# Picking embedding rows as an upper part and two bytes, with the conversions moved between engines

## The diff under test

Tables are no longer cut by subtraction. TensorE takes the upper 16 bits of a word as bf16 into one PSUM bank, and the two lower bytes, made bf16 by ScalarE (one of them times 256), into a second bank; ScalarE copies that sum out as an integer and VectorE joins both banks with a bitwise OR. The matmuls stay twelve for each place. Row numbers of the next block are spread at places 0 and 2 instead of 0 and 4. ScalarE issues the loads of tables 1 and 3. Matmuls on zeros are put ahead of and between TensorE's first tasks, and ten instead of six before the second layer. SyncE issues the copies of a stack's high parts before it waits for the low part. At the end, one copy of statistics is done before the last chunk's sums, and a wait of ScalarE is moved forward. Cut to its core:

```diff
@@ -31,6 +32,8 @@
 SPREAD_SLOTS = 2
+SPREAD_AT = (0, 2)
@@ -259,13 +262,11 @@
         spare_mlp = mlpW[:].rearrange("p g a m -> p (g a m)")[0:VP]
-        spare_ev = EV[:, 6:9, :, :].rearrange("p j s b -> p (j s b)")[0:VP, WP:]
         spare_hl = HL[:].rearrange("p j s k b -> p (j s k b)")
...
         tables = [spare_mlp[:, k * TABLE:(k + 1) * TABLE] for k in range(NB)]
-        rests = [spare_mlp[:, (NB + k) * TABLE:(NB + k + 1) * TABLE] for k in range(PART_SLOTS)]
-        lows_at = (NB + PART_SLOTS) * TABLE
-        lows = [spare_mlp[:, lows_at:lows_at + TABLE // 2].bitcast(BF16), spare_ev[:, 0:TABLE // 2].bitcast(BF16)]
+        lower = [spare_mlp[:, (NB + k) * TABLE:(NB + k + 1) * TABLE].bitcast(BF16).rearrange("p (two n) -> p two n", two=2)
+                 for k in range(PART_SLOTS)]
         hots = [spare_hl[0:VP, k * HOT // 2:(k + 1) * HOT // 2].bitcast(BF16) for k in range(HOT_SLOTS)]
@@ -277,6 +278,10 @@
+        def byte_of(words, k):
+            return words.bitcast(U8).rearrange("p (n four) -> p n four", four=4)[:, :, k]
         act1 = HL[:, 0, 0, :, :].bitcast(F32)
@@ -345,6 +350,15 @@
+        def table_rows(J):
+            first = J * FIELDS_PER_BLOCK * vocab
+            return emb[first:first + FIELDS_PER_BLOCK * vocab, :].rearrange(
+                "(f p k) e -> p f (k e)", f=FIELDS_PER_BLOCK, p=VP)
+        def table_places(J):
+            return tables[J].rearrange("p (f k) -> p f k", f=FIELDS_PER_BLOCK)
         mlp_groups = [range(c * NG // MLP_PIECES, (c + 1) * NG // MLP_PIECES) for c in range(MLP_PIECES)]
@@ -354,18 +368,13 @@
             def load_table(J):
-                first = J * FIELDS_PER_BLOCK * vocab
-                sp.dma_start(tables[J].rearrange("p (f k) -> p f k", f=FIELDS_PER_BLOCK),
-                             emb[first:first + FIELDS_PER_BLOCK * vocab, :].rearrange(
-                                 "(f p k) e -> p f (k e)", f=FIELDS_PER_BLOCK, p=VP)).then_inc(table_in[J], 16)
+                sp.dma_start(table_places(J), table_rows(J)).then_inc(table_in[J], 16)
...
             sp.dma_start(gate_down[:].rearrange("p j r -> p (j r)"), down).then_inc(down_in, 16)
-            load_table(1)
             sp.dma_start(w_low, pair_weights).then_inc(w_in, 16)
             sp.dma_start(up_raw, up).then_inc(up_in, 16)
-            for J in range(2, NB):
+            for J in (2, 4, 5):
                 load_table(J)
@@ -404,11 +413,13 @@
                 at, slot = field_at(i, n)
-                sp.wait_ge(lo_ready, n * NB + I + 1)
                 if at >= STACK_SLOTS:
...
                     sp.wait_ge(y_done, its_chunk * NG + last_of_field[before] + 1)
-                for q in range(4):
+                sp.wait_ge(hi_ready, n * NB + I + 1)
+                for q in (0, 2, 1, 3):
+                    if q == 1:
+                        sp.wait_ge(lo_ready, n * NB + I + 1)
                     sp.dma_start(stack[q * E:(q + 1) * E, slot, :, :].bitcast(F32),
@@ -503,7 +514,10 @@
             def gate_hidden(k, n):
-                pe.wait_ge(en_ready, n * NPAIR + k + 1)
+                if n == 0:
+                    pe.wait_ge(row_whole, 2 * (k + 1))
+                else:
+                    pe.wait_ge(en_ready, (n - 1) * NPAIR + k + 1)
                 if k == 0 and n >= 2:
@@ -562,12 +576,19 @@
                 elif kind == "rows":
-                    pe.wait_ge(en_ready, (n + 1) * NPAIR + k + 1)
+                    pe.wait_ge(en_ready, n * NPAIR + k + 1)
                 else:
...
+            def warm_up(times):
+                for _ in range(times):
+                    nc.tensor.matmul(Y[0][:, 0, :], a_stack[:, 0:PARTS], a_stack[:], start=True, stop=True)
+            pe.wait_ge(a_clear, 1)
+            warm_up(4)
             pe.wait_ge(ident_done, 1)
@@ -585,27 +606,33 @@
             def pick_rows(J):
-                slot = (J // 2) % 2
-                pe.wait_ge(parts_ready, J + 1)
-                if J == 4:
-                    pe.wait_ge(en_ready, 1)
-                parts = (upper(tables[J]), upper(rests[J % PART_SLOTS]), lows[J % PART_SLOTS])
+                upper_bank, lower_bank = Y[J % 2][:, 0, :], Y[J % 2][:, 1, :]
+                if J >= 2:
+                    pe.wait_ge(row_whole, J - 1)
+                pe.wait_ge(parts_ready, 2 * (J + 1))
+                parts = ((upper_bank, upper(tables[J]), True, True),
+                         (lower_bank, lower[J % PART_SLOTS][:, 0, :], True, False),
+                         (lower_bank, lower[J % PART_SLOTS][:, 1, :], False, True))
                 for k in range(PICK):
-                    if k % 4 == 0 and J + 1 < NB:
-                        spread_rows(2 * (J + 1) + k // 4)
+                    if k in SPREAD_AT and J + 1 < NB:
+                        spread_rows(2 * (J + 1) + SPREAD_AT.index(k))
                     pe.wait_ge(hot_ready, J * PICK + k + 1)
-                    for a, part in enumerate(parts):
+                    for bank, part, begins, ends in parts:
                         for r in range(FIELDS_PER_BLOCK):
                             at = (r * PICK + k) * E
-                            mm = nc.tensor.matmul(Y[slot][r * E:(r + 1) * E, J % 2, :], part[:, at:at + E],
+                            mm = nc.tensor.matmul(bank[r * E:(r + 1) * E, :], part[:, at:at + E],
                                                   hots[(J * PICK + k) % HOT_SLOTS][:, r * CB:(r + 1) * CB],
-                                                  start=(k == 0 and a == 0), stop=(k == PICK - 1 and a == len(parts) - 1))
+                                                  start=(k == 0 and begins), stop=(k == PICK - 1 and ends))
                     mm.then_inc(hot_used, 1)
+            warm_up(2)
             pe.wait_ge(pick_ready, 1)
...
             spread_rows(0)
+            warm_up(3)
             spread_rows(1)
+            warm_up(6)
             for k in range(NPAIR):
@@ -641,7 +668,7 @@
                 nc.tensor.matmul(Y[k][0:2 * M2, 0, :], bias2, ones, start=True, stop=False)
-            keep_awake(6)
+            keep_awake(10)
             for k in range(2):
@@ -655,6 +682,9 @@
         def _(act):
+            act.wait_ge(x_in, 16)
+            for J in (1, 3):
+                nc.scalar.dma_start(table_places(J), table_rows(J)).then_inc(table_in[J], 16)
             act.wait_ge(x_rows_done, 1)
@@ -666,11 +696,22 @@
+            def cut_table(J):
+                act.wait_ge(table_in[J], 16)
+                if J >= PART_SLOTS:
+                    act.wait_ge(hot_used, PICK * (J - PART_SLOTS + 1))
+                for to, (k, worth) in enumerate(((1, 256.0), (0, 1.0))):
+                    nc.scalar.activation(lower[J % PART_SLOTS][:, to, :], byte_of(tables[J], k), ACT.Copy, scale=worth
+                                         ).then_inc(parts_ready, 1)
+            def take_lower(J):
+                act.wait_ge(hot_used, PICK * (J + 1))
+                nc.scalar.copy(EV[:, ev_slot(J, 0), 0, :].bitcast(I32), Y[J % 2][:, 1, :]).then_inc(lower_taken, 1)
             def take_rows(k, slot, n):
-                if n == 0:
-                    act.wait_ge(hot_used, 2 * PICK * (k + 1))
-                else:
-                    act.wait_ge(t_done, (n - 1) * NPAIR + k + 1)
+                act.wait_ge(t_done, (n - 1) * NPAIR + k + 1)
                 for J in (2 * k, 2 * k + 1):
@@ -717,19 +758,24 @@
-            for J in range(NB):
-                if J == 2:
+            take_spread(0)
+            take_spread(1)
+            cut_table(0)
+            for J in range(1, NB):
+                if J == 1:
+                    cut_table(1)
+                take_spread(2 * J)
+                take_spread(2 * J + 1)
+                take_lower(J - 1)
+                if J + 1 < NB:
+                    cut_table(J + 1)
+                if J == 1:
                     act.wait_ge(w_in, 16)
                     nc.scalar.copy(w_high, w_low).then_inc(hi_w, 1)
+                if J == 3:
                     act.wait_ge(up_in, 16)
                     nc.scalar.copy(gate_up[:], up_raw).then_inc(hi_up, 1)
-                take_spread(2 * J)
-                take_spread(2 * J + 1)
-                if J == 3:
-                    take_rows(0, 0, 0)
-                if J == 5:
-                    take_rows(1, 1, 0)
-            take_rows(2, 0, 0)
+            take_lower(NB - 1)
             hidden(0)
@@ -788,23 +834,19 @@
-            def cut_table(J):
-                dve.wait_ge(table_in[J], 16)
-                if J >= PART_SLOTS:
-                    dve.wait_ge(hot_used, PICK * (J - PART_SLOTS + 1))
-                table, rest = tables[J], rests[J % PART_SLOTS]
-                nc.vector.tensor_tensor(rest, table, upper(table), ALU.subtract).then_inc(rest_done, 1)
-                dve.wait_ge(rest_done, J + 1)
-                nc.vector.tensor_tensor(lows[J % PART_SLOTS], rest, upper(rest), ALU.subtract).then_inc(parts_ready, 1)
-            cut_table(0)
+            def make_whole(J):
```

(20 more changed lines are left out.)

## The computation

```python
e = emb[x + OFFSETS]                               # (2048, 24, 32)
A = relu(relu(e.mean(axis=2) @ se_w1.T) @ se_w2.T) # a gate per field
v = e * A[:, :, None]
def _bilinear(t):                                  # for all 276 pairs of fields
    p = (einsum('bpe,pef->bpf', t[:, I_IDX], bl_W) + bl_b) * t[:, J_IDX]
    return p.reshape(B, -1)
h = bn_relu(concat([_bilinear(e), _bilinear(v)], axis=1) @ w1 + b1, g1, be1)
h = bn_relu(h @ w2 + b2, g2, be2)                  # batch norm over the 2048 samples
return sigmoid((h @ w3 + b3).squeeze(1))
```

## Baseline

| | |
|---|---|
| time, median of 3 runs | 556.38 us (554.96 to 560.16) |
| the profiled execution's own time | 554.1 us |
| its span in the profile | 552.3 us |
| busy in the span: PE, DVE, POOL, ACT | 509.2 us, 449.7 us, 289.3 us, 72.6 us |

### Profiler output for the unedited kernel

One profiled execution on the slowest core, in us unless ns is written; L12 is line 12 of the kernel. 1 busy time (PEld: TensorE's weight loads), 2 busy tenths in 40 slices (PEclk: granted clock), 3 DMA queues, 4 the chain that ended last, 5 costly groups with the idle time before them and its releaser, 6 DMA issues.

```text
span 552.3 us, 6952 instructions
## 1 busy us (share of the span) xinstructions
PE 509.2 (92%) x2506; PEld 215.1 (39%) x2506; DVE 449.7 (81%) x419; ACT 72.6 (13%) x83; POOL 289.3 (52%) x297
## 2 busy tenths in 40 slices
PE   3879739999989999999999899999999999999995
PEld 1323224344433344444434344444444444444442
DVE  4799748779869878878799697978898988999853
ACT  3422310010020011010110012010120200000004
POOL 6877777777777777777777777774000000000000
PEclk9989959999999999999999999999999999999998
DMA  6579969735555776185465944555548663647800
GB/s 144 151 164 206 213 184 275 197 86 141 128 136 128 185 173 157 33 203 118 109 150 126 215 120 113 121 125 127 129 104 196 144 139 74 141 101 163 192 17 1
DMA packets 49295, 77.70 MB, mean 141 GB/s; under 512 B 14514, under 2 KB 22122, under 8 KB 48110
## 3 DMA queue, kind: packets, MB, share of 16 engines
q1 hardware_dynamic: 40046, 72.53, 54.2%
q0 software_dynamic: 9216, 4.74, 5.5%
HBM read 14.30 MB, written 0.01 MB: 26 GB/s over the span
## 4 chain that ended last, share of the span: by engine, by line
PE 73%; DVE 8%; SPq 8%; DMA 7%; ACT 2%; issue 1%; DVEq 0%; ACTq 0%
PE sums L546 41%; PE Y L532 26%; SPq L412 6%; DMA mlpW<-in_emb 3%; DVE HL L810 2%; PE Y L600 2%; DVE Q L859 2%; DMA EV<-EV 2%; DMA stack<-HL 2%; PE sums L510 1%; PE Y L501 1%; SPq L366 1%; PE Y L519 1%; DVE mlpW L797 1%; PE Y L647 1%
## 5 line engine op out<-in xcount | busy, mean ns | idle before, releaser
L859 DVE SCALAR_TENSOR_TENSOR Q<-Y,pair_bias,EV 128x1024 f32<-128x1024 f32 x264 | 324.6, 1278 | 62.8 <-PE Y L532 40.7
L485 POOL DMA_INDIRECT nat<-in_emb,xs x288 | 287.3, 997 | 87.8 <-issue 87.5
L546 PE MATMUL sums<-Q,mlpW 128*64 128x512 f32 x1104 | 258.9, 601 | 0.0
L532 PE MATMUL Y<-stack,pairW 128*128 128x512 f32 x624 | 177.6, 417 | 14.9 <-issue 7.0
L532 PEld LDWEIGHTS Y<-stack,pairW 128*128 128x128 f32 x624 | 108.8, 190 | 115.0 <-issue 71.3
L546 PEld LDWEIGHTS sums<-Q,mlpW 128*64 128x64 f32 x1104 | 70.3, 136 | 139.5 <-issue 127.0
L713 ACT CAST HL<-EV 128x1024 fp32r<-128x1024 f32 x24 | 25.0, 1047 | 167.4 <-DMA stack<-HL 153.6
L600 PE MATMUL Y<-HL,mlpW 125*32 125x512 bf16 x480 | 36.9, 434 | 5.2 <-DVE HL L810 5.1
L810 DVE TENSOR_SCALAR HL<-Q,H 125x2048 bf16<-125x2048 f16 x48 | 32.9, 751 | 0.4 <-PE Y L600 0.3
L686 ACT COPY EV<-Y 128x1024 f32<-128x1024 f32 x12 | 12.2, 1015 | 142.1 <-PE Y L501 109.8
L840 DVE TENSOR_TENSOR HL<-EV,HL 128x1024 fp32r<-128x1024 f32 x24 | 29.2, 1216 | 1.1 <-ACT HL L713 1.1
(11 more groups left out here) (62 smaller groups left out, 93.7 us busy)
## 6 DMA issues: line engine op xcount, KB each, us to landing
stack<-HL SPq DMA_DIRECT2D x368, 128.0 KB
mix<-EV SPq DMA_DIRECT2D x24, 256.0 KB
nat<-in_emb,xs POOLq DMA_INDIRECT x288
mlpW<-in_mlp_weights SPq DMA_DIRECT2D x3, 1088.0 KB, 17.2
EV<-EV SPq DMA_DIRECT2D x24, 128.0 KB, 2.6
mlpW<-in_emb SPq DMA_DIRECT2D x6, 500.0 KB
pairW<-Q SPq DMA_DIRECT2D x8, 320.0 KB, 6.6
pairW<-EV SPq DMA_DIRECT2D x8, 320.0 KB, 12.8
```

The lines of the kernel that those rows point to most:

```text
L485: nc.gpsimd.indirect_dma_start(nat[:, nat_slot(J, n), t, r * E:(r + 1) * E], None, emb, bass.IndirectOffsetOnAxis(ap=xs[:, n * TB + t, f:f ...
L532: mm = nc.tensor.matmul(Y[slot][:, s, :], pairW[:, tile * PARTS:(tile + 1) * PARTS], stack[:, field_at(i, n)[1], s, :], start=(k == 0), st ...
L546: mm = nc.tensor.matmul(acc(n)[s * M1:(s + 1) * M1, :], mlpW[:, g, s, :], Q[:, where, s, :], start=(g == 0), stop=(g == NG - 1))
L859: nc.vector.scalar_tensor_tensor(out=Q[:, at % Q_SLOTS, :, :], in0=Y[slot][:], scalar=pair_bias[:, g:g + 1], in1=second, op0=ALU.add, op1= ...
```

## On the chip

New time over old: 1.014, so slower.

The changed kernel took 564.69 us in the median of four runs (559.34 to 566.87), the kernel before 555.67 us beside it: a ratio of 1.014, 95% interval 1.0093 to 1.0187. It is slower, where about 553 us were forecast. The profile is of a run of 559.34 us (span 557.5 us); a second one, of a run of 566.16 us, is shown with the experiments.

What follows compares the result with a forecast made beforehand. Row picking until 63.8 us, then an almost gapless TensorE, was taken to bound the kernel; gains in picking, stacks and tail, less costs, were summed to about -3.5 us, giving 552.8 us, range 547.8 to 556.8.

Steps and rivals of the forecast that it cites:

- +0.3 us: End of the picks: joining the last block was to cost 0.3 us more.
- The middle blocks: Picking of chunk 0's rows: ScalarE's chain behind each block's end makes a block take 8.1 us again, so little gain.
- The second block: Picking: it waits for table 2 and ScalarE's cast of the pair weights; 1 us of the gain given back.
- The loads: ScalarE's table loads: no term in the sum; named only as blocking ScalarE in the 559 us case.
- the forecast's sentence on how it might come out the other way: Loads block ScalarE and table 2 comes late, each block taking 9 us: 559 us; slower by over 1% given 0.07.
- The first block's gain: Start of picking: about 2.5 us, masks not waiting for two cuts, 48 matmuls in 2.83 instead of 5.31 us.
- The stacks: Copies of the stacks' high parts: they no longer wait for the low part, 1.23 us gained.
- The tail: Second layer at the end: 1.8 instead of 3.61 us if ten matmuls hold the clock.

## Afterwards

### Why the prediction was wrong

552.8 us were predicted, from about 3.5 us of gains; 564.69 were measured, 1.4% over the kernel before. **The main cause is ScalarE: it takes up its work in the order of the program, and the change put longer work in front of the short copies that TensorE's picks wait for. With the row numbers copied first, the loads back on SyncE and the rest of the change kept, the kernel took 551.61 us, 0.9921 of the kernel before instead of 1.014.** The change did so twice.

- **Conversions ahead of the row numbers.** Converting a table, which may first have to arrive, and casting the pair weights stood in front of the copy of the next row numbers, for which TensorE waits in the middle of a block. With ScalarE copying the row numbers first, and nothing else altered, the ratio to the kernel before fell from 1.014 (1.0093 to 1.0187) to 1.0026 (0.9995 to 1.0058); with the loads on SyncE, from 1.0109 to 0.9921. That is 1.1% and 1.9%, of some 556 us, 6 to 10 us.
- **Loads ahead of the first copy.** ScalarE issued two table loads before it turned the row numbers round. The second held it for 9.99 us, and the first pick started at 24.62 instead of 13.32 us. In the kernel before, this part alone made the time 1.0124 (1.006 to 1.0187) of what it was. With the row numbers first, it cost the difference between 1.0026 and 0.9921, a little over 1%.

The two overlap: with the loads back on SyncE alone, 1.0109, the interval still meets the changed kernel's. Moving the first copies to VectorE, past the held ScalarE, brought the first pick from 24.62 to 17.61 us but left the end of the first block at 32 us, since ScalarE then waited 6.05 us for table 1 with the next row numbers behind it. With both put right the kernel took 551.61 us, 0.9921 of the kernel before (0.9882 to 0.996). The forecast stood for 0.994 (3.5 us less than 556.38), but that the two agree is no proof of its sum: in the turned order three of the six blocks take 6.55, 7.40 and 5.18 us, which the sum had not got, the other three 8.3 to 11.2, and the profile of this kernel does not show where its gain lies.

The terms as the forecast states them (-2.5, +1, -1.23, -1.8 and +0.3 us) add up to -4.2 us and not to about -3.5; the loss does not come from that. In the first profile of the changed kernel the first pick is 11.30 us later, which had no term; the picks take 0.71 us less, where -2.5, +1 and +0.3 make -1.2; and in the second profile they take 6.51 us more.

Point by point:

- **The middle blocks** were put at 8.1 us, from ScalarE's chain of the lower bank's copy, two conversions and the copy of row numbers. Measured in the first profile: 8.13 us for the third block (from one lower-bank copy at 44.10 us to the next at 52.23), 8.86 and 8.14 for the next two. Right, and it was the warning that was read too mildly: the same chain with a late table or the weight cast in it is the second block.
- **The second block** was charged 1 us over the kernel before, where it takes 10.32. This term was mis-sized: in the first profile the block took 12.0 us (32.09 to 44.10), 1.7 more than before, in the second 13.3 (3.0 more), and with the loads back on SyncE 13.1. The sum had the wait for ScalarE, but not that TensorE comes back from it slowly, at first at about half its pace: behind stands of 3.13 to 5.16 us, 72 matmuls took 5.40 to 6.55 us in four profiled runs, where 4.07 is the time without such a stand.
- **The loads** were no term of the sum at all: two loads issued by ScalarE ahead of its first copy were put at nothing. They stood only in the forecast's sentence on how it might come out the other way, which had 559 us from a held ScalarE and a late table 2; what came late was the first pick, by 11.30 us, and table 1. This is the step that failed first. The profile before had the sign of it: of SyncE's four table loads issued from 9.45 us, which took 19.29 us together, one held it for 9.39 us and two for 4.81 and 4.63. No copy for TensorE stands behind them there, as SyncE only issues DMAs.

```profile
9.83 9.39 SPq L359 DMA_DIRECT2D mlpW<-in_emb  x1
```

- **The first block's gain** of 2.5 us needed the zeros to keep the clock up. In the first profile of the changed kernel the first 24 picks took 1.48 us, and from its first pick to the spread that opens the next one the block took 7.35 us against 9.62 before: the gain is there, 2.3 us. In the second profile, and with the loads back, the 24 took 2.75 us, right behind six matmuls on zeros, and the block of the second profile took 9.88: no gain. It can't be counted on.
- **The stacks** were put at 1.23 us: from the first gate matmul to the first pair product 9.87 us before (70.80 to 80.67), 8.76 after (82.10 to 90.86), 1.11 less. Right.
- **The tail** was put at 1.8 us, for the second layer: 3.61 us became 1.93. Right. The whole tail is 3.32 us shorter; of the rest, which had no term, 1.28 us is the load of ScalarE's function table, which now lies before the statistics are ready (from 544.11 us) and lay behind them (from 537.86).

On the held engine, the Trainium skill, page "Perfetto Trace Analysis", section "DMA Instruction — HWDGE (DVE, Sync)", says that the profiled time of a DMA instruction runs from when its semaphores are satisfied, over the making of its descriptors, to when the issuing sequencer is free for its next instruction. The trace agrees: ScalarE's next instruction starts at 15.01 us, its second load's issue having ended at 14.97 (4.39 and 10.58). The Trainium skill, page "DMA: Bandwidth & Descriptors", section "Issuing engines are not separate DMA queues", says that loads from several engines run on the same 16 DMA engines, and that a second issuing engine saves only issue time, "usually small relative to the DMA itself". The trace is in keeping with the first half: table 1, sent through ScalarE, came no sooner, by 24.45 us, where SyncE alone had had it there by 16.98. The second half does not hold here: one load's issue took 9.99 us, half of the 20 us from table 1's issue at 4.39 to its arrival.

What stays open: when a stand of TensorE is followed by slow matmuls. In two runs of the same kernel a wait of about 2.25 us was followed once by 72 matmuls in 4.07 us, once in 5.75; and in the turned order with the loads on SyncE the first block's 72 took 5.97 us with no stand over 1.43 us since TensorE's first matmul. Open too is where that kernel's gain lies. And it was not tried to issue the loads from an engine that nobody waits for.

### What to carry to other kernels

Before giving an idle engine a load to issue or a conversion to make, list what other engines wait for from it next: an engine at 13% of its time can still be the one that everything waits for, since its work is done in order. Put the short copies that feed the bottleneck first, and work that can wait for a transfer behind them; here the same instructions in another order were worth 6 to 10 us. And price a stand of TensorE with the slower matmuls that can come behind it, not by its length alone.

### What the runs showed that was not expected

- Issuing a 500 KB load took 0.56 us for ScalarE's first and 9.99 us for its second, right behind it.
- Matmuls on zeros right ahead did not make sure of the pace: behind six of them (2.93 us) 24 picks took 1.48 us in one run and 2.75 in four others, and behind six at twice the pace (1.66 us) they took 2.38. With the loads back on SyncE, where the 24 took 2.75 us from 14.2 to 17 us, the clock column read 1.00 all the same; the durations, not the column, told the pace.
- In the one profile with both parts put right, of a run of 555.3 us, the sooner end of the picks met another limit: they were over at 60.06 us, and TensorE then stood 15.30 us before the first pair product, with the transfers at a share of 1.0. Whether the faster runs of that kernel stood as long, no trace shows.
